# A decoder kernel on eight cores: Pool's weight splits ordered behind the norms, and five pieces of work moved

## The chip, the cores and the metric

One Trainium2 chip, eight cores. Each core computes one of the eight sequences of the batch, with all the weights; the cores exchange nothing. The metric is the device time in microseconds of the slowest core. Three runs of the kernel before gave 384.45, 384.87 and 386.84 us, median 384.87.

TensorE (PE) multiplies matrices, its weight loads are listed as PEld. VectorE (DVE), ScalarE (ACT) and GpSimd (POOL, in the text Pool) work element by element, each through its own list of instructions in order. SyncE (SP) issues the transfers. Engines wait for each other on semaphores.

## What is computed

Per core `x` is 256 tokens of 512 features, `ctx` another 256 x 512. The reference applies six blocks in a row, each on the normalised input and added back:

```
x = x + L0_attn(norm(x))      causal, 16 heads of 32
x = x + L0_xattn(norm(x), ctx)  attention over features: softmax(q^T k) v
x = x + L0_ffn(norm(x))       gated gelu, weights and activations cast to float8
x = x + L1_attn(norm(x))      not causal
x = x + L1_xattn(norm(x), ctx)  8 heads over feature rows
x = x + L1_ffn(norm(x))       experts
norm(x) = (x - mean) / sqrt(var + 1e-5)
L1_ffn: p = softmax(x gate_w^T); the two largest of 8 experts, weighted with p;
        each expert silu(x w1^T) * (x w2^T) @ w3^T, plus a shared one of double width
```

## The kernel before, in words

**Stages.** The six blocks are called attn0, feature, mlp, attn1, head and experts. Tokens lie on the 128 partitions in two tiles (NT = 2). A list of steps for each stage and engine (`PLANS`) is written out by hand and sets the order of all work; Pool has one list for the whole program. A step is a letter and numbers: in Pool's list `N3` is the power that makes 1/sqrt(var) of norm 3 (`norm_pool`), `L140` the first half of weight load 14 (`convert_pool`), `B` a bias addition, `C` the low part of a context tile, `S` the selection matrix, `G` the clearing of the gate rows.

**Two-part numbers.** Products that need more than bfloat16 keep a high and a low part of both factors: hi = bf16(a), lo = a - hi, and TensorE forms hi·hi, hi·lo and lo·hi. For weights ACT casts the high part (`convert_scalar`, L442) out of the staging buffer `stage`, and DVE (`convert_vector`, L453) or Pool (`convert_pool`, L464) subtracts. For float8 weights one cast is enough (ACT L444, DVE L456).

**Weights.** 30 loads go through three staging slots: 0 to 3 and 12 to 15 are attention weights (q, k, v, out), 4 to 11 the float8 ones, 16 to 29 the expert groups 0 to 13, of two hidden tiles each. SyncE issues load n once both halves of load n-3 are converted, since they share a slot. The two parts of the expert groups stand in a ring of four, groups 0 and 1 in `freg` and 2 and 3 in `wreg`, where the other weights stood before.

**A norm.** DVE takes the statistics of both tiles, Pool the power (L600), and DVE writes the two normalised tiles `y` (L594, `norm_vector`). In attn0, mlp, attn1 and experts TensorE transposes each tile (L617), ACT takes the high part and DVE the low part, and the first products follow. In feature and head ACT and DVE split `y` as it lies. While DVE works at a norm, TensorE runs dummy products (`H`, L611), twelve to a step.

**Around the change.** In attention, DVE's `S` steps take row maxima out of PSUM (L892, L896; in head L1387) and write their negative in two bf16 parts with two tiny instructions: L902 and L905, in head L1393 and L1396. TensorE transposes them (the `R` step, in head `r`), ACT copies the rows behind the queries, and the exponentials follow (`B`, in head `t`). In the experts stage DVE first splits the gate weights (`w`, L1579 and L1581), then takes the low parts of the transposed tiles (L1585). The selection matrix of zeros and ones, which spreads a gate weight over an expert's rows, is made by Pool in the place of `ctx` in memory, so it waits until both context tiles are split.

Of the kernel before, what the change touches and what calls it, by code (L numbers as in the profile page):

```python
# [1780 lines left out]
```

## Time and profile before

| | |
|---|---|
| median of 3 runs | 384.87 us (384.45 to 386.84) |
| the profiled execution, slowest core | span 383.4 us (cores 377.5 to 383.4) |
| PE busy | 323.9 us (84%), 2664 matmuls |
| DVE busy | 248.9 us (65%) |
| ACT busy | 191.2 us (50%) |
| Pool busy | 84.6 us (22%), 68 instructions |
| chain that ended last, by engine | PE 63%, DVE 18%, DMA 7%, ACT 5%, POOL 3%, issue 2% |

The norms of the six stages write their tiles from 6.87, 79.26, 99.61, 139.09, 202.43 and 250.39 us on, and the experts' last product ends near 379.5. So the last stage takes a third of the span.

How to read it: an engine's busy share is a mean over stages that are bound by different things. The chain of waits goes back from the last instruction to what released it; a line with a large share of it and little work of its own is worth a look.
### The profile page before, as it was taken

Reading aid. Unit: us, or ns where it says so; the run is one execution under the profiler, and the core shown is the slowest. Engines: PE = TensorE matmul, PEld = TensorE weight load, DVE = VectorE, ACT = ScalarE, POOL = GpSimd, SP = SyncE. Lnnn points to the kernel's source line nnn. Section 1 sums busy time; section 2 is a strip of 40 time slices with the busy share of each in tenths; the row PEclk is TensorE's granted clock in tenths of the full one; section 3 lists DMA queues with packets and bytes.
Section 4 is the critical chain, followed back from the end, with each engine's and each line's share of the span. In section 5 each row is a group of like instructions: output and inputs, shape, how many; then the busy total and the mean of one; then the engine's idle time right before and its main releaser. Section 6 shows DMA issues by size and latency. Waiting matters only on the chain.

```text
span 383.4 us, 6649 instructions; the slowest of 8 cores (377.5 to 383.4 us)
## 1 busy us (share of the span) xinstructions
PE 323.9 (84%) x2664; PEld 216.6 (56%) x2680; DVE 248.9 (65%) x430; ACT 191.2 (50%) x292; POOL 84.6 (22%) x68
## 2 busy tenths in 40 slices
PE   2289699879497848999899898934999999999996
PEld 2267466443486347766465232433868677876773
DVE  2357589847829772776858987695146596754563
ACT  1645477748038662336737877311147547535330
POOL 5491001006910059300000000094000000006500
PEclk9999899989889896999999999985999999999999
DMA  7989989694500007800000000026502646761001
GB/s 167 339 230 300 279 251 300 209 251 191 206 2 0 3 0 246 257 2 2 1 2 2 0 2 1 2 82 174 239 2 84 188 143 246 251 203 42 2 0 55
DMA packets 10846, 47.46 MB, mean 124 GB/s; under 512 B 1584, under 2 KB 1584, under 8 KB 10816
## 3 DMA queue, kind: packets, MB, share of 16 engines
q1 hardware_dynamic: 10816, 47.04, 38.6%
q8 instruction: 21, 0.34, 0.4%
q14 instruction: 9, 0.07, 0.1%
HBM read 45.64 MB, written 0.52 MB: 120 GB/s over the span
## 4 chain that ended last, share of the span: by engine, by line
PE 63%; DVE 18%; DMA 7%; ACT 5%; POOL 3%; issue 2%; SPq 1%; ACTq 0%; DVEq 0%; POOLq 0%
PE bank L1507 20%; PE bank L1520 9%; PE bank L671 5%; DVE sb_y L594 4%; DMA sb_stage<-mlp_w 4%; PE bank L1311 4%; PE bank L697 4%; PE bank L775 3%; DMA sb_stage<-attn_w 3%; PE bank L1127 2%; POOL sb_wreg L464 2%; PE bank L788 2%; PE bank L611 2%; PE bank L1306 2%; PE bank L1115 2%
## 5 line engine op out<-in xcount | busy, mean ns | idle before, releaser
L464 POOL TENSOR_TENSOR sb_wreg<-sb_stage,sb_wreg 128x1024 bf16<-128x1024 f32 (+1 forms) x16 | 38.2, 2408 | 100.8 <-ACT sb_wreg L442 100.8
L1507 PE MATMUL bank<-sb_yhi_reg,sb_freg 128*128 128x256 bf16 x256 | 47.4, 282 | 6.1 <-DVE sb_ylo_reg L1585 6.1
L442 ACT CAST sb_wreg<-sb_stage 128x1024 bf16<-128x1024 f32 (+1 forms) x28 | 33.4, 1229 | 21.2 <-DMA sb_stage<-attn_w 12.1
L1507 PE MATMUL bank<-sb_ylo_reg,sb_freg 128*128 128x256 bf16 x128 | 36.1, 282 | 0.0
L600 POOL TENSOR_TENSOR sb_rstd<-sb_var,sb_neghalf 128x2 f32<-128x2 f32 x6 | 4.2, 697 | 137.0 <-DVE sb_var L591 137.0
L1507 PE MATMUL bank<-sb_yhi_reg,sb_wreg 128*128 128x256 bf16 x192 | 33.8, 273 | 0.0
L697 PE MATMUL bank<-sb_yhi_reg,sb_wreg 128*128 128x256 bf16 x128 | 25.8, 295 | 7.5 <-DVE sb_ylo_reg L867 7.2
L1507 PEld LDWEIGHTS bank<-sb_yhi_reg,sb_freg 128*128 128x128 bf16 x256 | 25.9, 101 | 10.9 <-DVE sb_ylo_reg L1585 6.5
L617 PE MATMUL bank<-sb_ident,sb_y 128*128 128x128 f32 x32 | 7.6, 392 | 22.5 <-DVE sb_y L594 22.5
L1507 PE MATMUL bank<-sb_ylo_reg,sb_wreg 128*128 128x256 bf16 x96 | 26.2, 273 | 0.0
L1555 ACT ACTIVATE sb_work<-bank 128x256 f32<-128x256 f32 x28 | 10.6, 380 | 30.9 <-PE bank L1507 30.9
L671 PE MATMUL bank<-sb_split,sb_place 128*96 128x256 bf16 x128 | 20.2, 289 | 6.1 <-DVE sb_split L872 4.7
L611 PEld LDWEIGHTS bank<-sb_ident 128*128 128x128 bf16 x384 | 23.9, 103 | 2.3 <-issue 1.4
L611 PE MATMUL bank<-sb_ident 128*128 128x128 bf16 x384 | 24.7, 228 | 0.0
L442 ACT CAST sb_freg<-sb_stage 128x1536 bf16<-128x1536 f32 x16 | 23.0, 1470 | 0.6 <-DMA sb_stage<-moe_w 0.4
L453 DVE TENSOR_TENSOR sb_freg<-sb_stage,sb_freg 128x1536 bf16<-128x1536 f32 x10 | 17.5, 1755 | 8.6 <-ACT sb_freg L442 8.6
L594 DVE TENSOR_SCALAR sb_y<-sb_x,sb_mv,sb_rstd 128x512 f32<-128x512 f32 x12 | 19.4, 1660 | 4.9 <-POOL sb_rstd L600 4.9
L1561 ACT CAST sb_work<-sb_work 128x256 bf16<-128x256 f32 x28 | 11.1, 402 | 22.5 <-DVE sb_work L1641 19.5
L1520 PE MATMUL bank<-sb_freg,sb_work 128*128 128x512 bf16 x92 | 20.8, 379 | 0.2
L1387 DVE TENSOR_REDUCE sb_rowmax<-bank 128x1 f32<-128x512 f32 x32 | 20.0, 682 | 1.5 <-PE bank L1284 1.4
L1641 DVE TENSOR_TENSOR sb_work<-sb_work,bank 128x256 f32<-128x256 f32 x28 | 11.7, 420 | 13.8 <-PE bank L1507 13.3
L1507 PEld LDWEIGHTS bank<-sb_yhi_reg,sb_wreg 128*128 128x128 bf16 x192 | 18.8, 98 | 3.0
(186 smaller groups left out, 734.2 us busy)
## 6 DMA issues: line engine op xcount, KB each, us to landing
sb_stage<-moe_w SPq DMA_DIRECT2D x28, 768.0 KB, 6.7
sb_stage<-mlp_w SPq DMA_DIRECT2D x16, 768.0 KB, 9.9
sb_stage<-attn_w SPq DMA_DIRECT2D x16, 512.0 KB, 8.4
sb_x<-x SPq DMA_DIRECT2D x2, 256.0 KB, 3.2
sb_bias_v<-attn_bv SPq DMA_DIRECT2D x1, 512.0 KB, 11.0
sb_bias_o<-attn_bo SPq DMA_DIRECT2D x1, 512.0 KB, 13.1
sb_selreg<-ctx SPq DMA_DIRECT2D x1, 512.0 KB, 14.1
sb_ct<-ctx_t SPq DMA_DIRECT2D x1, 512.0 KB, 9.1
```

The costliest lines, as they stand in the source:

```text
L442: nc.scalar.copy(there[0], whole).then_inc(s.hi[n], 1)
L453: nc.vector.tensor_tensor(there[1], whole, there[0], ALU.subtract).then_inc(s.lo[n % SLOTS][part], 1)
L464: nc.gpsimd.tensor_tensor(there[1], whole, there[0], ALU.subtract).then_inc(s.lo[n % SLOTS][part], 1)
L594: nc.vector.tensor_scalar(m.y[:, i, :], m.x[:, i, :], m.mv[:, i, 0:1], m.rstd[:, i:i + 1], ALU.subtract, ALU.mult).then_inc(s.y_ready, 1)
L611: nc.tensor.matmul(bank[:, 0:P], m.ident16[:, :], m.ident16[:, :], start=True, stop=True)
L671: ins = nc.tensor.matmul(out, stat, mov, start=(n == 0), stop=(n == len(terms) - 1))
L697: ins = nc.tensor.matmul(bank[:, 0:S], stat, mov, start=(c == 0 and n == 0), stop=(c == KC - 1 and n == 2))
L1311: ins = nc.tensor.matmul(dst[32 * r:32 * r + 32, :], stat(r), h.prob[:, k, r, :], start=(k == 0), stop=(k == KC - 1))
L1387: nc.vector.tensor_reduce(m.rowmax[:, half, at:at + 1], h.A[n % 3][:, :], AX.X, ALU.max).then_inc(s.ha_free, 1)
L1507: ins = nc.tensor.matmul(bank[t % 2][:, 0:S], w[which][:, c, :], y[:, c, :], start=(c == 0 and k == 0), stop=(c == KC - 1 and k == 2))
L1520: ins = nc.tensor.matmul(x.O[i][:, :], hid[t % 4][:, rows], w3[w], start=(t == 0 and k == 0), stop=(t == TILES - 1 and k == 2))
L1641: nc.vector.tensor_tensor(x.hid[t % 4], scaled, x.H2[b][:, 0:S], ALU.mult).then_inc(s.hid_ready, 1)
```

## The change

Pool gets a step `y`, which only waits: after the power of norm 1 for the low parts of the feature tiles, after norm 3 for the normalised tiles, after norm 4 for the low parts of the head tiles, after norm 5 for the normalised tiles. `S` moves from behind norm 2 to before norm 1, in attn0; ACT's cast of the second context tile (`c1`) moves forward with it. The low parts of expert groups 1 and 2 (loads 17 and 18) move from behind norm 5 to behind norm 4, and those of group 3 (load 19) from DVE in head to Pool. ACT's casts of load 17 move from head to the end of attn1. DVE's split of the gate weights moves from experts to attn0, with memory of its own. The q and k biases get a semaphore of their own.

```diff
@@ PLANS["attn0"], ACT
-... P12 P02 R00 Z020 L041 P03
+... P12 P02 R00 Z020 c1 L041 P03
-Z131 B210 B211 c1 R30 L080 R31 ...
+Z131 B210 B211 R30 L080 R31 ...
@@ PLANS["attn0"], DVE
-S20 V0 L070 L061 L071 Q0 S21 ...
+S20 V0 L070 L061 L071 w Q0 S21 ...
@@ PLANS["attn1"], ACT
-... C1 R30 R31 B300 B301 B310 B311 C2 C3 L180 L181
+... C1 L170 R30 R31 B300 B301 L171 B310 B311 C2 C3 L180 L181
@@ PLANS["head"], ACT
-t0F t10 t11 L170 r11 ... t1F L171
+t0F t10 t11 r11 ... t1F
@@ PLANS["head"], DVE
-s18 s19 s1A s1B s1C s1D s1E s1F L190 q0 L191 q1
+s18 s19 s1A s1B s1C s1D s1E s1F q0 q1
@@ PLANS["experts"], DVE
-N w T0 T1 m00 ...
+N T0 T1 m00 ...
@@ Signals, load_sync
+        self.bias_qk_in = sem("bias_qk_in")
-    sp.dma_start(m.bias_qk[:, :, :], dram["attn_bqk"]).then_inc(s.bias_in, 16)
+    sp.dma_start(m.bias_qk[:, :, :], dram["attn_bqk"]).then_inc(s.bias_qk_in, 16)
@@ attention_scalar, step P
-            act.wait_ge(s.bias_in, 48)
+            act.wait_ge(s.bias_qk_in, 16)
@@ attention_vector, step V
+            if layer == 0:
+                v.wait_ge(s.bias_in, 32)
@@ new step of Pool
+def norm_done_pool(pool, nc, m, s, norm):
+
+    if norm == NORM["head"]:
+        pool.wait_ge(s.hy_lo, NT)
+    elif norm == NORM["feature"]:
+        pool.wait_ge(s.fy_lo, NT)
+    else:
+        pool.wait_ge(*y_tile_ready(s, norm, NT - 1))
@@ moved out of expert_vector
+def gate_weights_vector(v, nc, m, s):
+
+    v.wait_ge(s.gate_w_in, 16)
+    nc.vector.tensor_copy(m.gw16[:, 0], m.gate_w[:, :, :]).then_inc(s.gw_parts, 1)
+    v.wait_ge(s.gw_parts, 1)
+    nc.vector.tensor_tensor(m.gw16[:, 1], m.gate_w[:, :, :], m.gw16[:, 0], ALU.subtract).then_inc(s.gw_parts, 1)
```

What it does to the lists is seen in three places. First Pool from the context split in attn0 to the splits of norm 1 (`selreg` is the selection matrix, `hi12` the high part of load 12). Before:

```order
L982 TENSOR_TENSOR sb_c_lo<-sb_selreg,sb_c_hi 128x512 [waits context_hi]
L600 TENSOR_TENSOR sb_rstd<-sb_var,sb_neghalf 128x2 [waits bn_done]
L464 TENSOR_TENSOR sb_wreg<-sb_stage,sb_wreg 128x1024 [waits hi12] x2
L464 TENSOR_TENSOR sb_wreg<-sb_stage,sb_wreg 128x1024 [waits hi13] x2
L600 TENSOR_TENSOR sb_rstd<-sb_var,sb_neghalf 128x2 [waits bn_done]
L567 MEMSET sb_selreg 128x2816 [waits context_lo]
L569 AFFINE_SELECT sb_selreg<-sb_selreg 128x2816 [waits zeroed]
L572 AFFINE_SELECT sb_selreg<-sb_selreg 128x2816 [waits zeroed]
```

Now:

```order
L996 TENSOR_TENSOR sb_c_lo<-sb_selreg,sb_c_hi 128x512 [waits context_hi]
L569 MEMSET sb_selreg 128x2816 [waits context_lo]
L571 AFFINE_SELECT sb_selreg<-sb_selreg 128x2816 [waits zeroed]
L574 AFFINE_SELECT sb_selreg<-sb_selreg 128x2816 [waits zeroed]
L602 TENSOR_TENSOR sb_rstd<-sb_var,sb_neghalf 128x2 [waits bn_done]
L466 TENSOR_TENSOR sb_wreg<-sb_stage,sb_wreg 128x1024 [waits hi12,fy_lo]
L466 TENSOR_TENSOR sb_wreg<-sb_stage,sb_wreg 128x1024 [waits hi12]
L466 TENSOR_TENSOR sb_wreg<-sb_stage,sb_wreg 128x1024 [waits hi13] x2
L602 TENSOR_TENSOR sb_rstd<-sb_var,sb_neghalf 128x2 [waits bn_done] x2
```

The three selection instructions stand right behind the context split, the two powers of norms 2 and 3 have nothing between them, and the first split behind norm 1 also waits for the low tiles (`fy_lo`).

Second Pool at norms 4 and 5, in head and experts. Before:

```order
L600 TENSOR_TENSOR sb_rstd<-sb_var,sb_neghalf 128x2 [waits bn_done] x2
L464 TENSOR_TENSOR sb_freg<-sb_stage,sb_freg 128x1536 [waits hi17]
L464 TENSOR_TENSOR sb_wreg<-sb_stage,sb_wreg 128x1536 [waits hi18]
L464 TENSOR_TENSOR sb_freg<-sb_stage,sb_freg 128x1536 [waits hi17]
L464 TENSOR_TENSOR sb_wreg<-sb_stage,sb_wreg 128x1536 [waits hi18]
L1663 MEMSET sb_work 128x256
```

Now:

```order
L602 TENSOR_TENSOR sb_rstd<-sb_var,sb_neghalf 128x2 [waits bn_done]
L466 TENSOR_TENSOR sb_freg<-sb_stage,sb_freg 128x1536 [waits hi17,hy_lo]
L466 TENSOR_TENSOR sb_freg<-sb_stage,sb_freg 128x1536 [waits hi17]
L466 TENSOR_TENSOR sb_wreg<-sb_stage,sb_wreg 128x1536 [waits hi18] x2
L466 TENSOR_TENSOR sb_wreg<-sb_stage,sb_wreg 128x1536 [waits hi19] x2
L602 TENSOR_TENSOR sb_rstd<-sb_var,sb_neghalf 128x2 [waits bn_done]
L1679 MEMSET sb_work 128x256 [waits y_ready]
```

Six halves stand between the two norms, where none stood, and only the clearing of the gate rows is left behind norm 5.

Third ACT at the end of attn1 (`qreg` the row copies, `work` the exponentials). Before:

```order
L843 CAST sb_heads_hi<-sb_work 128x256 [waits heads_ready]
L828 COPY sb_qreg<-bank 2x2x256 [waits mrow_full] x2
L837 ACTIVATE sb_work<-bank 128x512 [waits b_full,pv_done] x4
L843 CAST sb_heads_hi<-sb_work 128x256 [waits heads_ready] x2
L442 CAST sb_wreg<-sb_stage 128x1536 [waits o_full,w_in0_0]
```

Now:

```order
L855 CAST sb_heads_hi<-sb_work 128x256 [waits heads_ready]
L444 CAST sb_freg<-sb_stage 128x1536 [waits mo_full,w_in2_0]
L840 COPY sb_qreg<-bank 2x2x256 [waits mrow_full] x2
L849 ACTIVATE sb_work<-bank 128x512 [waits b_full,pv_done] x2
L444 CAST sb_freg<-sb_stage 128x1536 [waits mo_full,w_in2_1]
L849 ACTIVATE sb_work<-bank 128x512 [waits b_full,pv_done] x2
L855 CAST sb_heads_hi<-sb_work 128x256 [waits heads_ready] x2
L444 CAST sb_wreg<-sb_stage 128x1536 [waits o_full,w_in0_0]
```

One cast of group 1 stands before the last row copies, the other in the middle of the last four exponentials.

## Rows read from the trace of the kernel before

**Rows 1.** Spans of the cores: span and mean granted clock.

```profile
core 6: 383.4 us, clock 0.949
```

**Rows 2.** Stretches: length, busy time (count) of PE, PEld, DVE, ACT, POOL; clock, DMA.

```profile
107.20:111.00 3.80, 3.80 (x29) 3.05 (x27) 0.69 (x1) 0.59 (x1) 0.10 (x1) 0.74 0.02 4
146.50:150.00 3.50, 3.48 (x17) 2.50 (x18) 0.21 (x1) 0.47 (x1) 3.50 (x2) 0.50 0.88 356
264.20:269.50 5.30, 5.27 (x25) 3.66 (x26) 0.00 (x0) 0.38 (x1) 0.00 (x0) 0.50 0.99 310
269.50:379.50 110.00, 109.53 (x862) 82.36 (x869) 63.26 (x116) 50.04 (x79) 12.55 (x4) 1.00 0.35 118
```

**Rows 3.** Timeline of DVE at the norms: start, duration (us), line, operation.

```profile
79.26 1.00 DVE L594 TENSOR_SCALAR sb_y<-sb_x,sb_mv,sb_rstd 128x512 f32<-128x512 f32 x2 [0.82 <-POOL sb_rstd L600]
...
99.61 5.29 DVE L594 TENSOR_SCALAR sb_y<-sb_x,sb_mv,sb_rstd 128x512 f32<-128x512 f32 x2 [0.80 <-POOL sb_rstd L600]
...
139.09 4.59 DVE L594 TENSOR_SCALAR sb_y<-sb_x,sb_mv,sb_rstd 128x512 f32<-128x512 f32 x2 [0.81 <-POOL sb_rstd L600]
...
250.39 6.54 DVE L594 TENSOR_SCALAR sb_y<-sb_x,sb_mv,sb_rstd 128x512 f32<-128x512 f32 x2 [0.80 <-POOL sb_rstd L600]
...
259.95 3.02 DVE L1581 TENSOR_TENSOR sb_work<-sb_gate_w,sb_work 128x32 bf16<-128x32 f32 x1
```

**Rows 4.** Timeline of Pool.

```profile
65.07 1.16 POOL L982 TENSOR_TENSOR sb_c_lo<-sb_selreg,sb_c_hi 128x512 bf16<-128x512 f32 x1 [33.68 <-ACT sb_c_hi L976]
...
89.94 8.51 POOL L464 TENSOR_TENSOR sb_wreg<-sb_stage,sb_wreg 128x1024 bf16<-128x1024 f32 x4 [10.72 <-ACT sb_wreg L442]
...
99.52 2.44 POOL L567 MEMSET sb_selreg<- 128x2816 bf16 x1
102.04 2.59 POOL L569 TENSOR_SCALAR_AFFINE_SELECT sb_selreg<-sb_selreg 128x2816 bf16<-128x2816 bf16 x1
...
147.71 6.14 POOL L464 TENSOR_TENSOR sb_freg<-sb_stage,sb_freg 128x1536 bf16<-128x1536 f32 x2
153.82 2.48 POOL L947 TENSOR_TENSOR sb_x<-sb_x,sb_bias_o 128x512 f32<-128x512 f32 x2
```

**Rows 5.** Timeline of DVE inside the stages.

```profile
41.44 0.96 DVE L456 CAST sb_freg<-sb_stage 128x1536 fp8e4<-128x1536 f32 x1 [3.65 <-DMA sb_stage<-mlp_w]
...
65.32 0.93 DVE L902 TENSOR_SCALAR sb_negmax<-sb_rowmax 128x4 bf16<-128x4 f32 x1
...
89.89 0.68 DVE L1043 TENSOR_REDUCE sb_small<-bank 128x1 f32<-128x512 f32 x1
...
157.66 0.17 DVE L902 TENSOR_SCALAR sb_negmax<-sb_rowmax 128x4 bf16<-128x4 f32 x1
...
211.07 0.17 DVE L1393 TENSOR_SCALAR sb_negmax<-sb_rowmax 128x8 bf16<-128x8 f32 x1
```

**Rows 6.** Timeline of TensorE at the starts of stages.

```profile
81.55 0.38 PE L996 MATMUL bank<-sb_yhi_reg,sb_c_lo 128*128 128x512 bf16 x1 [2.19 <-DVE sb_ylo_reg L1039]
...
102.39 1.09 PE L617 MATMUL bank<-sb_ident,sb_y 128*128 128x128 f32 x4 [3.31 <-DVE sb_y L594]
...
146.52 0.37 PE L697 MATMUL bank<-sb_yhi_reg,sb_wreg 128*128 128x256 bf16 x1 [0.32 <-DVE sb_ylo_reg L867]
...
253.84 0.63 PE L617 MATMUL bank<-sb_ident,sb_y 128*128 128x128 f32 x4 [2.69 <-DVE sb_y L594]
```

**Rows 7.** Timeline of ACT.

```profile
20.98 0.47 ACT L818 ACTIVATE sb_split<-bank,sb_bias_qk 128x256 bf16<-128x256 f32 x1 [1.56 <-DMA sb_bias_o<-attn_bo]
...
37.69 1.48 ACT L444 ACTIVATE sb_freg<-sb_stage 128x1536 fp8e4<-128x1536 f32 x1 [0.71 <-DMA sb_stage<-mlp_w]
...
190.00 2.30 ACT L837 ACTIVATE sb_work<-bank 128x512 f32<-128x512 f32 x4
```

**Rows 8.** Two lines of DVE: count, shortest/median/longest in ns, first and last start.

```profile
L905 DVE SCALAR_TENSOR_TENSOR sb_negmax<-sb_rowmax,sb_negmax x16: 165/166/168, 31.4 to 188.1; 128x4 bf16<-128x4 f32 x16
...
L1645 DVE TENSOR_TENSOR sb_work<-sb_work x28: 407/418/1989, 279.6 to 376.1; 128x256 bf16<-128x256 f32 x28
```

More of the change, by code:

```diff
@@ L107 @@
         "ACT": """
-L000 L010 L011 T0 T1 L020 L001 L021 P10 P00 P11 P01 Z000 L030 L031 c0 Z101 Z110 Z111 P12 P02 R00 Z020 L041 P03
+L000 L010 L011 T0 T1 L020 L001 L021 P10 P00 P11 P01 Z000 L030 L031 c0 Z101 Z110 Z111 P12 P02 R00 Z020 c1 L041 P03
 L040 Z021 R01 Z120 L050 B000 B001 R10 B010 R11 B011 B100 R20 Z030 B101 B110 B111 Z031 P13 C0 Z130 B200 B201 R21
-Z131 B210 B211 c1 R30 L080 R31 B300 B301 B310 B311 C1 C2 L090 C3 L110 L100 L101 L111
+Z131 B210 B211 R30 L080 R31 B300 B301 B310 B311 C1 C2 L090 C3 L110 L100 L101 L111
 """.split(),
@@ L113 @@
 N T0 T1 L000 L001 P10 P00 P11 P01 Z001 Z010 Z100 L030 S00 S01 P12 P02 Z011 L031 L051 S10 P03 V1 S11 Z121 L060
-S20 V0 L070 L061 L071 Q0 S21 P13 C0 Q1 S30 S31 L081 Q2 C1 C2 Q3 C3 L091 A
+S20 V0 L070 L061 L071 w Q0 S21 P13 C0 Q1 S30 S31 L081 Q2 C1 C2 Q3 C3 L091 A
 """.split(),
@@ L163 @@
 y0 y1 z00 L190 z02 L191 z10 z11 r00 z12 z13 t00 t01 t02 t03 t04 t05 t06 r01 t07 t08 t09 t0A t0B t0C t0D r10 t0E
-t0F t10 t11 L170 r11 t12 t13 t14 t15 t16 t17 t18 t19 t1A t1B t1C t1D t1E t1F L171
+t0F t10 t11 r11 t12 t13 t14 t15 t16 t17 t18 t19 t1A t1B t1C t1D t1E t1F
 """.split(),
@@ L190 @@
         "Pool": """
-I M N0 L010 L011 K L020 L021 B0 C0 C1 N1 L120 L121 L130 L131 N2 S N3 L140 L141 L150 L151 L160 L161 B1 N4 N5 L170
-L180 L171 L181 G L270 L271 L280 L281
+I M N0 L010 L011 K L020 L021 B0 C0 C1 S N1 y1 L120 L121 L130 L131 N2 N3 y3 L140 L141 L150 L151 L160 L161 B1 N4 y4
+L170 L171 L180 L181 L190 L191 N5 y5 G L270 L271 L280 L281
 """.split(),
@@ L237, in __init__ @@
         self.gate_w = sb("gate_w", [P, KC, E], F32)
+        self.gw16 = sb("gw16", [P, 2, KC, E], BF16)
         self.bn = sb("bn", [P, NT, 6], F32)
@@ L929, in attention_vector @@
     steps = {"N": lambda: norm_vector(v, nc, m, s, a.norm), "S": maxima, "Q": normalise, "C": lower_heads,
-             "A": add_output}
+             "A": add_output, "w": lambda: gate_weights_vector(v, nc, m, s)}
     for item in order(a.name, "DVE"):
@@ L943, in bias_pool @@
     if layer == 0:
-        pool.wait_ge(s.bias_in, 48)
+        pool.wait_ge(s.bias_in, 32)
     pool.wait_ge(*y_tile_ready(s, norm, NT - 1))
@@ L1444, in __init__ @@
         self.row = work[:, 3600:3600 + 4 * NT].rearrange("p (k i) -> p k i", k=4)
-        self.gw16 = work[:, 3616:3616 + KC * E].bitcast(BF16).rearrange("p (w c e) -> p w c e", w=2, c=KC)
+        self.gw16 = m.gw16[:, :, :, :]
         self.comb_t = work[:, 4096:4096 + S // 2].bitcast(BF16)
@@ L1575, in wide @@
         return a.unsqueeze(2).to_broadcast([P, NT, E])
-    def gate_weights():
-        v.wait_ge(s.gate_w_in, 16)
-        nc.vector.tensor_copy(x.gw16[:, 0], m.gate_w[:, :, :]).then_inc(s.gw_parts, 1)
-        v.wait_ge(s.gw_parts, 1)
-        nc.vector.tensor_tensor(x.gw16[:, 1], m.gate_w[:, :, :], x.gw16[:, 0], ALU.subtract).then_inc(s.gw_parts, 1)
     def turned(i):
@@ L1650, in add_output @@
             nc.vector.tensor_tensor(m.x[:, i, :], m.x[:, i, :], x.O[i][:, :], ALU.add).then_inc(s.x_done, 1)
-    steps = {"N": lambda: norm_vector(v, nc, m, s, x.norm), "w": gate_weights, "T": turned, "g": gate_step,
+    steps = {"N": lambda: norm_vector(v, nc, m, s, x.norm), "T": turned, "g": gate_step,
              "m": hidden, "l": lower_hidden, "A": add_output}
```

6 lines of the change are left out of this document (3 added, 3 removed).

## The prediction, made before the changed kernel was timed

> **What bounds the kernel now.** I read the spans of the cores first: the slowest, core 6, spans 383.4 us [rows 1]. That is 1.5 us under the median of the three runs (384.87). The sum below is made against the span and carried to the median, so 1.5 us of launch and end stay as they are.
>
> Next I read the table by stretches. In the last one, 269.5 to 379.5, TensorE is busy 109.53 of 110.00 us at clock 1.00 [rows 2]: the experts stage is bound by TensorE, so what counts there is when it starts and at which clock. Ahead of it lies a stretch of 5.3 us at clock 0.50, and ahead of that one TensorE's wait for the normalised tiles.
>
> Third, the DVE timeline at the norms [rows 3]. Two normalising instructions (L594) take 1.00 us together in the feature stage. They take 5.29 in the feed-forward stage, 4.59 in the second attention and 6.54 in the experts stage. The split of the gate weights (128x32) is two instructions of this kind, the second 3.02 us, and they end 6.1 us after the tiles. In the Pool timeline of the same moments [rows 4], Pool is idle in the feature stage, and in the others it runs instructions of 2.2 to 3.1 us back to back (at the experts norm four weight halves, 12.5 us). So each of these DVE instructions lasts about one Pool instruction: a DVE instruction that arrives while Pool runs is held until it ends, then goes, and the next one is held again. All of it lies on the path: TensorE waits for the tiles.
>
> Not every DVE instruction is held. A reduction out of PSUM keeps its 0.68 us at 89.89, where Pool is splitting [rows 5, 4]. A cast or tensor_scalar from SBUF is held even when tiny: L902 with four elements a partition takes 0.93 us at 65.32 instead of 0.17, and ends with the Pool instruction of 65.07 [rows 5, 4]. A tensor_tensor with both inputs in SBUF is held too: the 28 L1645 last 0.42 us at the median and up to 1.99 [rows 8], the long ones beside Pool's last weight splits.
>
> **The change, part by part.**
>
> *Feed-forward start.* Nothing is left on Pool behind norm 2. The tiles take 1.00 instead of 5.29: 4.3 won. TensorE then idles about 1 us before the transposes instead of 3.31 [rows 6]. After the 2.19 us of idling at 81.55 and the 3.31 at 102.39 it worked at the low level (1.2 GHz; the four transposes at 102.39 last 1.09, those at 253.84, at 2.4 GHz, 0.63); gaps of up to 0.8 us in this trace leave it high. I take high, the nearer end. Then the transposes behind the second tile last 0.63 and not 1.09, and the stretch 107.2 to 111.0, granted 0.74, is 1.0 shorter [rows 2]. With the warm-up matmuls that is 0.7 + 1.0. Sum -6.0; with a low clock -3.5, since the first transposes are no longer hidden behind the held tile.
>
> *Second attention start.* Pool now waits for both tiles: 4.59 becomes 1.00, of which 0.4 is lost because both transposes follow each other: -3.2. The gap before them is about 1.5 us and another follows, so I leave the low clock of 146.5 to 150.0 [rows 2] where it is; if it goes, 1.7 more. In return Pool's four splits of 2.1 to 2.2, two of 3.07 and two bias additions of 1.24 [rows 4] start 1.1 later against work that starts 3.2 earlier. L902 of the first scores (157.66, 0.17) [rows 5] moves to about 154.5, into the last split (ending near 155.0), and its partner L905 behind the next instruction, to 156.3. That is 1.6 late, of which the order on TensorE hides some: +1.0. Together -2.2 (between -5.8 and 0).
>
> *First attention: selection matrix and context split.* The second context tile's cast (0.62 on ACT) goes into the 0.71 idle at 37.69 [rows 7]. Pool then runs its 1.15 us subtraction and the three selection instructions of 2.44, 2.59 and 2.60 from about 38.5 to 46. In there DVE has L456 at 41.44 [rows 5], which is what the chain of waits runs through. Held to the end of the first affine select: +2.5. Then L902 (43.5 before, behind four reductions) is held by the second one: +1.5. Given back: the 0.76 of L902 at 65.32, some 0.2 of ACT. Net +3.0; between +1.5 (Pool half an instruction earlier) and +4.0. The gate split adds two DVE instructions of some 0.1 to 0.2, beside 0.27 of idle: 0.1, inside the rounding.
>
> *q/k bias alone.* ACT waits 1.56 us for the last bias at 20.98 [rows 7]. TensorE's first product ends about 20.2, so 0.6 can be won, but DVE stands 3.65 us waiting for a weight transfer before 41.44 [rows 5], which was issued behind Pool's split and not behind the bias. Worth 0; if that transfer came earlier, 0.6. The new wait on the other two biases costs nothing, for those had landed by 20.98.
>
> *End of second attention.* ACT now casts expert group 1 there, two halves of about 1.48, as the cast of the same size at 37.69 [rows 7]. The first stands before two row copies, with some 0.3 us of idling to fill, the second between the four last exponentials (2.30 from 190.00). Their end goes from 192.3 to 194.4: +2.1. TensorE's last sums wait for them, and the output products follow at once, with no slack. If ACT found room for one, +1; if both count, +3. The load itself is issued once Pool has split load 14, near 145, forty us earlier, so its 6.7 us are hidden.
>
> *Head.* Pool runs six halves of 3.07 [rows 4] from 205.0 on, when the low parts of the tiles are done, to 223.5. The reductions are free of it, but after every eight come L1393 (tiny tensor_scalar) and L1396 (tiny, two SBUF inputs) [rows 5]. L1393 at 211.07 meets the end of the second half; L1396 is held by all of the third: +3.0. The next pair starts near 219.8 and is through at 223.6, when Pool ends, instead of 217.2 (L1393 came at 216.86 there): +6.4. If the first pair just misses an edge, it is 6.1 and then 6.6, so the sum hardly depends on it. TensorE has its row transposes in order behind these and waits twice 3 us, so some work behind goes at the low clock: +1.0. What leaves the stage (two DVE subtractions, two ACT casts of group 1) stands beside TensorE work there: 0. Together +7.4; between +0.5 and +9.
>
> The row for L1396's kind alone would say otherwise: sixteen L905 last 165 to 168 ns, two of them near Pool instructions [rows 8]. By it the second of each pair is free, and the sum would be 368.7. But both near ones began just after Pool had ended (that at 66.29 behind the one of 65.07 and 1.16 us [rows 4]), so I go by L1645. The Trainium skill (SBUF — State Buffer, Who interferes with whom) states that a DVE instruction with two SBUF inputs contends with a GpSimd instruction that reads SBUF; by that rule the second of each pair is held, and the sum would be 376.1.
>
> *Experts start.* The tiles end at 251.4 instead of 256.9, and the 6.1 of gate split is gone. In the second attention TensorE's product started 2.83 behind the second tile [rows 3, 6]; with 0.63 transposes for 1.09 that is 2.3 to 2.4. So the first product goes from 264.2 [rows 2] to 253.7: -10.5. Idling before it is about 1.3 us instead of some 6, so the 5.27 us of matmuls at clock 0.50 [rows 2] take half: -2.6. Sum -13.1 (-10 to -13.5). The experts' own path is unchanged, and loads 20 to 22, issued so far when Pool had split groups 1 and 2 behind norm 5, come in the head stage.
>
> Sum: +3.0 - 6.0 - 2.2 + 2.1 + 7.4 - 13.1 = -8.8, hence **376.1**.
>
> **Rivals.**
> 1. *Tiny instructions with two inputs are not held.* For it: rows 8. Against: L1645 and the gate split's second instruction. Head +0.5, second attention 0.5 less: **368.7**. Chance 0.22.
> 2. *The clock falls at the stage starts all the same.* For: the gap of 2.19 sufficed, and gaps of 1.0 to 1.5 don't occur as such. Against: all gaps below 0.8. Feed-forward 2.5 and experts 2.6 dearer: **381.2**. Chance 0.16.
> 3. *Slower: Pool's moved splits hold the reductions as well.* Then DVE gets one instruction per Pool instruction in the head: six in 18.5 us, which costs 18.5 - 6 x 0.61 = 14.8 and not 7.4; in the first attention 7.7 - 1.2 = 6.5 and not 4.0. That gives **386.0**. It decides from 8.8 us of additional holding on. Against it: the reduction at 89.89. Chance 0.05.
>
> My forecast has 0.55, and 0.02 is for none of these. The range takes rivals 1 and 2 and the bounds of the head: 367.5 to 381.5. A measurement here can tell about 1% (3.8 us) from nothing: faster than 381.0 are nearly all of the forecast, rival 1 and half of rival 2, 0.83; within 1% 0.14; slower 0.03.
>
> **What would show it.** L594 at 0.5 to 0.6 us in all six norms, and the gate split well under 1 us; TensorE's first experts product 2.3 to 2.4 behind the tile at clock 1.00. In the head L1393 or L1396 at up to 3 us for two pairs, with TensorE waiting before the row transposes. L456 near 41 us at 2 to 3.5 us. ACT's group-1 cast between the last exponentials, the output products 2 us later against the stage's start. I am wrong if the head grows by less than 3 us, if clock 0.50 stands at the start of the experts, or if the first attention doesn't grow.

## The result

The changed kernel takes 381.37 us at the median of four runs (379.76 to 382.58), the kernel before 384.66 beside it: ratio 0.9889, 95% interval 0.9849 to 0.993. So the gain is about 1%, 3.3 us. The prediction said 8.8; it has the direction right and the size wrong by more than half. The measured time is next to rival 2's 381.2, but by chance: rival 2's mechanism, the low clock at the starts of the feed-forward and experts stages, did not occur.

Times and stages are compared between executions in which neither die of the chip ran slower than the other.

The profiled execution took 379.76 us, its slowest core spans 377.7. Before, the slowest core had 383.4 [rows 1], but that core was an outlier: the medians over the eight cores are 378.9 before and 377.05 after. I therefore compare stages by medians. A stage runs from the start of one norm's power on Pool (L600, now L602) to the next one's; the first starts with the span, the last ends with it.

| us | attn0 | feature | mlp | attn1 | head | experts |
|---|---|---|---|---|---|---|
| before | 75.70 | 19.58 | 39.47 | 63.25 | 47.98 | 133.72 |
| changed | 79.54 | 20.44 | 33.88 | 65.15 | 57.11 | 120.64 |
| difference | +3.8 | +0.9 | -5.6 | +1.9 | +9.1 | -13.1 |
| forecast | +3.0 | 0 | -6.0 | -0.1 | +7.4 | -13.1 |

The two big gains came, and more than expected was given back. Four cores of the changed kernel take 33.5 and 65.9 us for the feed-forward and the second attention, the other four 34.3 to 34.7 and 64.2 to 64.4, so the medians 33.88 and 65.15 lie between two groups. The section on the prediction says what tells them apart.

The page after is that of core 1: DVE has 13 us less to do (nothing is held at the norms, and the low part of group 3 is Pool's now, while other instructions are held elsewhere); in the clock's row slices of 6 to 8 stand where the second attention ends and the head runs.

```profile
span 376.6 us, 6670 instructions; the slowest of 8 cores (375.2 to 377.7 us)
...
PE 326.3 (87%) x2680; PEld 214.7 (57%) x2680; DVE 236.1 (63%) x428; ACT 191.6 (51%) x292; POOL 90.7 (24%) x70
...
PEclk9789899989998999899889768999999999999999
```

Timeline of DVE in the changed kernel (start, duration, line), core 6, at norms 2, 3 and 5, then in the first attention and the head; the last line is Pool's, four of its six splits in the head:

```profile
101.27 1.00 DVE L596 TENSOR_SCALAR sb_y<-sb_x,sb_mv,sb_rstd 128x512 f32<-128x512 f32 x2 [0.81 <-POOL sb_rstd L602]
...
134.72 1.00 DVE L596 TENSOR_SCALAR sb_y<-sb_x,sb_mv,sb_rstd 128x512 f32<-128x512 f32 x2 [0.80 <-POOL sb_rstd L602]
...
257.81 1.00 DVE L596 TENSOR_SCALAR sb_y<-sb_x,sb_mv,sb_rstd 128x512 f32<-128x512 f32 x2 [0.80 <-POOL sb_rstd L602]
...
39.85 1.73 DVE L458 CAST sb_freg<-sb_stage 128x1536 fp8e4<-128x1536 f32 x1 [2.60 <-DMA sb_stage<-mlp_w]
...
42.67 1.32 DVE L916 TENSOR_SCALAR sb_negmax<-sb_rowmax 128x4 bf16<-128x4 f32 x1
...
56.20 0.19 DVE L1590 TENSOR_TENSOR sb_gw<-sb_gate_w,sb_gw 128x32 bf16<-128x32 f32 x1
...
209.34 0.17 DVE L1407 TENSOR_SCALAR sb_negmax<-sb_rowmax 128x8 bf16<-128x8 f32 x1
209.55 2.99 DVE L1410 SCALAR_TENSOR_TENSOR sb_negmax<-sb_rowmax,sb_negmax 128x8 bf16<-128x8 f32 x1
...
219.56 2.13 DVE L1407 TENSOR_SCALAR sb_negmax<-sb_rowmax 128x8 bf16<-128x8 f32 x1
221.73 0.17 DVE L1410 SCALAR_TENSOR_TENSOR sb_negmax<-sb_rowmax,sb_negmax 128x8 bf16<-128x8 f32 x1
...
209.42 12.24 POOL L466 TENSOR_TENSOR sb_wreg<-sb_stage,sb_wreg 128x1536 bf16<-128x1536 f32 x4
```

The three norms that took 5.29, 4.59 and 6.54 [rows 3] take 1.00, and the gate split's second instruction 0.19 instead of 3.02. In exchange two instructions in the first attention, two in the head and the first pair of tiny instructions in the second attention (shown with e8_pairs) are held. The held ones end with an instruction of Pool: 209.55 + 2.99 is 212.5, where the first of the four splits ends, and 219.56 + 2.13 is 221.7, where the last one does.

The stretches of the same core (length; PE, PEld, DVE, ACT, POOL busy; clock; DMA) show what was not foreseen. At 42 to 50, 184 to 192 and 214 to 229 us the granted clock is 0.56 to 0.63: mostly the lower of TensorE's two levels, 1.2 GHz instead of 2.4. Before, the clock was 1.00 from 157.9 to 222, in which the second attention's end and the head's first half lay. The last three rows take a closer look: the clock is 0.50 in 152 to 155, and at the end of the second attention it falls at 186.

```profile
42.00:46.00 4.00, 1.36 (x8) 1.21 (x9) 3.11 (x7) 0.23 (x1) 3.93 (x2) 0.58 1.05 218
46.00:50.00 4.00, 4.00 (x31) 3.36 (x30) 2.95 (x8) 3.24 (x5) 0.59 (x1) 0.56 0.84 289
...
184.00:192.00 8.00, 5.73 (x45) 2.45 (x43) 2.18 (x5) 4.30 (x7) 0.00 (x0) 0.63 0.01 2
...
214.00:222.00 8.00, 6.67 (x17) 1.78 (x17) 6.69 (x10) 5.37 (x10) 7.66 (x3) 0.61 0.84 226
222.00:229.00 7.00, 6.66 (x27) 1.82 (x27) 5.30 (x10) 3.99 (x6) 0.00 (x0) 0.61 0.53 190
...
152.00:155.00 3.00, 3.00 (x13) 2.03 (x13) 2.53 (x6) 1.17 (x2) 0.73 (x1) 0.50 0.98 311
...
185.00:186.00 1.00, 0.47 (x3) 0.23 (x4) 0.34 (x2) 1.00 (x3) 0.00 (x0) 1.00 0.00 0
186.00:187.00 1.00, 0.44 (x2) 0.02 (x1) 0.00 (x0) 1.00 (x1) 0.00 (x0) 0.51 0.00 0
```

TensorE's timeline shows what came ahead of each: it stood 4.08 us, then 2.01 behind the first pair of the second attention, then 0.99 and 0.84 at that stage's end, then 2.84 and, from 220.6 on, some 1.3 in the head. The wait of 1.41 before 187.85 began only at 186.4, when the clock was already low. The products behind are slow (L787, eight in 1.08 to 1.11 us). In the first attention the wait is not new: before, core 6 stood 3.21 us at that place, with a stretch at the low clock behind it, and the other seven cores 2.12 us or less, with none.

```profile
44.64 1.09 PE L683 MATMUL bank<-sb_split,sb_place 128*96 128x256 bf16 x4 [4.08 <-DVE sb_split L884]
...
151.58 0.39 PE L753 MATMUL bank<-sb_ident,sb_negmax 128*2 128x128 bf16 x4 [2.01 <-DVE sb_negmax L919]
...
183.75 0.38 PE L753 MATMUL bank<-sb_ident,sb_negmax 128*2 128x128 bf16 x4 [0.99 <-ACT sb_qreg L840]
...
185.51 0.93 PE L767 MATMUL bank<-sb_qreg,sb_kreg 98*128 98x256 bf16 x4 [0.84 <-ACT sb_work L849]
187.85 1.08 PE L787 MATMUL bank<-sb_work 128*32 128x256 f32 x8 [1.41 <-ACT sb_work L849]
...
212.59 0.61 PE L1307 MATMUL bank<-sb_ident,sb_negmax 128*2 128x128 bf16 x8 [2.84 <-DVE sb_negmax L1410]
...
261.13 0.28 PE L1521 MATMUL bank<-sb_yhi_reg,sb_freg 128*128 128x256 bf16 x1 [1.57 <-DVE sb_ylo_reg L1601]
```

### The profile page after: what moved, and what is told of

It is laid out like the page before. It is cut to its first block, busy times and chain, and to the rows that moved or that the text cites. A ratio compares the mean times of both kernels' runs of the same rounds, so it can differ in the third digit from the quotient of the medians.

```text
span 376.6 us, 6670 instructions; the slowest of 8 cores (375.2 to 377.7 us)
## 1 busy us (share of the span) xinstructions
PE 326.3 (87%) x2680; PEld 214.7 (57%) x2680; DVE 236.1 (63%) x428; ACT 191.6 (51%) x292; POOL 90.7 (24%) x70
## 4 chain that ended last, share of the span: by engine, by line
PE 62%; DVE 12%; issue 10%; DMA 7%; ACT 4%; POOL 3%; SPq 1%; ACTq 0%; POOLq 0%; DVEq 0%
PE bank L1521 20%; PE bank L1534 9%; PE bank L683 5%; PE bank L1325 4%; DMA sb_stage<-mlp_w 4%; PE bank L787 3%; DMA sb_stage<-attn_w 3%; PE bank L623 3%; PE bank L709 2%; PE bank L1320 2%; POOL sb_wreg L466 2%; PE bank L800 2%; PE bank L767 2%; DVE sb_rowmax L1401 2%; PE bank L1298 2%
## 5 line engine op out<-in xcount | busy, mean ns | idle before, releaser
L466 POOL TENSOR_TENSOR sb_wreg<-sb_stage,sb_wreg 128x1024 bf16<-128x1024 f32 (+1 forms) x18 | 43.7, 2453 | 100.2 <-ACT sb_wreg L444 99.1
L1521 PE MATMUL bank<-sb_yhi_reg,sb_freg 128*128 128x256 bf16 x256 | 44.9, 273 | 1.6 <-DVE sb_ylo_reg L1601 1.6
L602 POOL TENSOR_TENSOR sb_rstd<-sb_var,sb_neghalf 128x2 f32<-128x2 f32 x6 | 4.2, 697 | 148.3 <-DVE sb_var L593 148.3
L1521 PE MATMUL bank<-sb_ylo_reg,sb_freg 128*128 128x256 bf16 x128 | 34.9, 273 | 0.0
L1521 PE MATMUL bank<-sb_yhi_reg,sb_wreg 128*128 128x256 bf16 x192 | 33.8, 273 | 0.0
L709 PE MATMUL bank<-sb_yhi_reg,sb_wreg 128*128 128x256 bf16 x128 | 24.4, 286 | 7.9 <-DVE sb_ylo_reg L879 7.9
L623 PEld LDWEIGHTS bank<-sb_ident 128*128 128x128 bf16 x384 | 22.6, 100 | 2.2 <-issue 1.4
L1401 DVE TENSOR_REDUCE sb_rowmax<-bank 128x1 f32<-128x512 f32 x32 | 20.4, 684 | 5.4 <-PE bank L1298 5.4
L623 PE MATMUL bank<-sb_ident 128*128 128x128 bf16 x384 | 23.4, 222 | 0.0
L1375 ACT ACTIVATE sb_work<-bank 128x512 f32<-128x512 f32 x32 | 17.8, 596 | 8.4 <-PE bank L1320 7.8
L1534 PE MATMUL bank<-sb_freg,sb_work 128*128 128x512 bf16 x96 | 21.7, 379 | 0.0
L849 ACT ACTIVATE sb_work<-bank 128x512 f32<-128x512 f32 (+1 forms) x32 | 16.5, 544 | 8.4 <-PE bank L767 5.4
L683 PEld LDWEIGHTS bank<-sb_split,sb_place 128*96 128x96 bf16 x128 | 14.2, 130 | 11.3 <-DVE sb_split L884 6.1
```

Of the source, the lines that this page charges most:

```text
L466: nc.gpsimd.tensor_tensor(there[1], whole, there[0], ALU.subtract).then_inc(s.lo[n % SLOTS][part], 1)
L623: nc.tensor.matmul(bank[:, 0:P], m.ident16[:, :], m.ident16[:, :], start=True, stop=True)
L683: ins = nc.tensor.matmul(out, stat, mov, start=(n == 0), stop=(n == len(terms) - 1))
L709: ins = nc.tensor.matmul(bank[:, 0:S], stat, mov, start=(c == 0 and n == 0), stop=(c == KC - 1 and n == 2))
L849: nc.scalar.activation(a.prob[:, g % 2, k, 2 * pair:2 * pair + 2, q0:S], a.B[k][:, :].rearrange("p (j n) -> p j n", j=2)[:, :, q0:S], ACT.Exp,
L1375: nc.scalar.activation(h.prob[:, k, r, :], h.B[i % 2][:, :], ACT.Exp, scale=h.scale).then_inc(s.h_exp, 1)
```

## The experiments

Two theories: (A) the losses are what the moved work costs at its new place, by holding DVE or by standing in ACT's order; (B) beside that, TensorE's waits there are followed by stretches at the low clock, which cost as much again. Stage lengths are medians over the cores, as above. For most kernels there are only one or two times, so the stage lengths carry the verdict.

**Pool's head splits undone** (e2_head_back): the splits of groups 1 and 2 stand behind norm 5's tiles, that of group 3 is on DVE again.

```diff
@@ Pool
-N4 y4 L170 L171 L180 L181 L190 L191 N5 y5 G ...
+N4 N5 y5 L170 L180 L171 L181 G ...
@@ PLANS["head"], DVE
-s1E s1F q0 q1
+s1E s1F L190 q0 L191 q1
```

> One part of the change undone: expert groups 1 and 2 are split by Pool behind norm 5 again (but behind its tiles), group 3's low part by DVE in head. Stage lengths are from one norm's power on Pool to the next, median of the eight cores; before: head 48.0, experts 133.7; changed kernel: 57.1 and 120.6. My theory (Pool's splits hold the tiny two-input instructions behind the row maxima, and the clock falls while TensorE waits): head 48.0, experts 120.6, all other stages as in the changed kernel, so about 9 us faster than it (372). Rival A, the 9.1 us in head come from what was moved on ACT and DVE or from the transfers of loads 20 to 22: head stays above 55. Rival B, the splits have to hold something wherever they are: experts grows by 6 to 9 us.

Head 57.11 to 47.98, the length of before to a hundredth; experts 120.63, unchanged; time 370.2. (That is 11.2 less than the changed kernel. The first attention and the feature stage, which the edit does not touch, are 1.1 and 0.9 shorter in this execution.) So the move into the head cost 9.1 us and bought nothing: behind the tiles of norm 5 the four splits hide as well as in the head.

**ACT's casts back in the head** (e3_head_act_back), on top of that.

```diff
@@ PLANS["attn1"], ACT
-C1 L170 R30 R31 B300 B301 L171 B310 B311
+C1 R30 R31 B300 B301 B310 B311
@@ PLANS["head"], ACT
-t11 r11 ... t1F
+t11 L170 r11 ... t1F L171
```

> As e2, and ACT's two casts of expert group 1 back from the end of attn1 to head. attn1 was 63.3 before and is 65.2 (median) in the changed kernel, though its start is some 4 to 6 us shorter. Theory: the casts between the last exponentials cost 2.1 by themselves and about 2.4 more because the clock falls to its low level in the gap of 1.4 us; so attn1 goes down by 4.6 to about 60.6 and L787's last 32 products run at full clock. Rival: only the 2.1 of waiting, attn1 63. Second rival: the loss stems from Pool's splits at the start of attn1, nothing changes. Head 48.0 to 48.3 either way.

Second attention 65.12 to 61.37, head still 47.98; time 366.85. The 65.12 is again a median between two groups: cores at 64.3 gain some 3, and cores at 65.9 to 66.2 gain 4.5 to 4.8, since all eight are now at 61.4 (60.6 was expected). So the casts and what follows them cost 3.75 on average. What is left, 63.25 to 61.37, is the start of the stage: -1.9, forecast -2.2; e8_pairs below shows what that small number is made of.

**Selection matrix behind norm 2's tiles** (e4_sel_mlp): the changed kernel, with `S` out of the first attention.

```diff
@@ Pool
-C1 S N1 y1 L120 L121 L130 L131 N2 N3 ...
+C1 N1 y1 L120 L121 L130 L131 N2 y2 S N3 ...
```

> The changed kernel with the selection matrix back behind norm 2, but behind its tiles (Pool waits for them first). attn0 is 79.5 in the changed kernel and was 75.7 before (medians of the cores). Theory: the three selection instructions hold DVE's float8 cast and the tiny instructions in attn0; without them attn0 is 75 to 76, L458 near 40 us takes 0.96 again, and the mlp stage stays at 33.5 to 34.7, since DVE has nothing to do there for the first 7 us after its tiles. Rival: attn0's 3.8 us come from the context cast or the gate split moved into it, or from a transfer that lands late: attn0 stays above 78. Second rival: mlp grows by 3 or more, since the selection reaches into DVE's work.

First attention 79.54 to 75.90, feed-forward 34.52 (seven cores at 34.4 to 34.6, one at 33.49, the two values of the changed kernel); time 376.06. The matrix costs 3.6 in the first attention and nothing measurable behind the tiles.

**The waits alone** (e1_waits_only): all three edits together. What remains of the change are Pool's waits behind the tiles, the gate split and the early cast of the second context tile in the first attention, and the bias signal.

> Only the waits for the tiles, the gate split in attn0, the context cast and the bias signal are kept; the selection matrix stands behind norm 2's tiles, the splits of groups 1 and 2 behind norm 5's, group 3 and ACT's casts where they were. Theory: gains of the starts without the costs: attn0 75.7, feature 20, mlp 33.9, attn1 60.6, head 48.0, experts 120.6; about 364, ratio to before 0.945 to 0.955. Rival A (the moves were needed, since behind norm 5 the splits make TensorE wait for group 1): experts 124 or more, about 368. Rival B (each stage's loss is the price of the earlier start, whatever is moved): time near 377.

364.52 and 364.86 us, stages 75.86, 19.59, 33.48, 61.39, 47.98 and 120.64. The same kernel again, with more times (e10_waits_again):

> The same kernel as e1_waits_only (waits y1, y2, y3, y5, gate split in attn0, bias signal; the splits of groups 1 and 2 behind norm 5, group 3 on DVE, ACT's group-1 casts in head), taken again with more rounds. Expected 364.5 +- 1 us, ratio to the kernel before 0.95 (0.94 to 0.955); second attention 61.4, head 47.98.

366.0 us, ratio to the kernel before 0.9499 (0.9477 to 0.9521), stages within 0.5 of those but for a feature stage of 20.43. The time is half a microsecond above the bound I had set. Without any of the moves of weight work the change is worth 5%, not 1%.

**The bias signal alone** (e7_bias_only), on the kernel before.

> The kernel before with the signal of its own for the q and k biases, nothing else. attn0 was 75.7 before (74.2 to 78.5 over the cores). Theory: ACT's first bias activation no longer waits 1.6 us, but DVE still waits for its float8 half near 40 us, so attn0 is 75 to 76.5 and the rest as before: head 48.0, experts 133.7, attn1 63.3. Rival: the earlier start carries through, attn0 74 or less.

385.08 beside 383.27 for the kernel before, first attention 76.05 against 75.70, a difference as between executions: worth 0, as forecast.

**Dummy products in TensorE's gaps** (e5_dummies at the end of the second attention, e9_head_dummies in the head, e11_attn0_dummies in the first attention, e12_all_dummies all of them). Nothing else changes: Pool and ACT work as in the changed kernel. Nothing reads the dummies.

```diff
@@ PLANS["attn1"], PE (h: 12 dummy products)
-W20 R30 W21 R31 B300 B301 B310 B311 W30
+W20 R30 W21 h R31 B300 B301 h B310 B311 h W30
@@ PLANS["head"], PE (D0, D1: 48 each)
-z12 s09 s0A r00 ... t06 s11 r01
+z12 s09 s0A D0 r00 ... t06 s11 D1 r01
@@ PLANS["attn0"], PE (d: 48)
-B000 P03 V1 R01 Z021
+B000 P03 V1 R01 d Z021
```

> The changed kernel with three times twelve dummy products in attn1, at the three places near its end where TensorE waits for ACT (before R31, before B310, before W30). They change nothing else. attn1 is 64.2 to 66.0 over the cores. Theory: of the 4 us that ACT's two casts cost there (e3), some 2 come from the clock, which falls in the gap of 1.4 us and stays low for the sums and the first output products; with the gap filled it stays high: attn1 62.5 to 63.5 (median) and granted clock 1.00 in the stretch of the last sums. Rival: the gap as such is the whole cost, the low clock is hidden behind DVE's reciprocal: attn1 stays at 65.

Second attention 61.94 (cores at 61.9 or 63.6; changed kernel 64.3 or 65.9): 2.3 to 2.4 less; time 376.95. ACT's casts are still where they were. In TensorE's timeline (core 1) the wait ahead of the sums is down to 0.88 and the sums run at full speed, and the clock of 184 to 192 is 1.00:

```profile
186.31 0.83 PE L623 MATMUL bank<-sb_ident 128*128 128x128 bf16 x12
188.03 0.64 PE L787 MATMUL bank<-sb_work 128*32 128x256 f32 x8 [0.88 <-ACT sb_work L851]
```

> The changed kernel with 48 dummy products before each of the two row transposes in head that wait for a held DVE instruction. head is 57.1 against 48.0 before. Theory: 6.6 of the 9.1 us are DVE being held, 2.5 are TensorE at its low clock behind its waits of 2.8 and 1.3 us; with dummies head is 54.5 to 55. Rival: the stage is bound by DVE's reductions there, the clock costs nothing: 57 as before, or more if the dummies come in the way.

Head 57.11 to 53.98, half a microsecond below what was expected, time 375.83. DVE's timeline now shows the second pair held too, since the reductions ahead of it come sooner; no core has a stretch at the low clock in the head any more. So 6.0 of the 9.1 is holding, for both pairs by their second instruction, and 3.1 was the clock:

```profile
206.64 0.17 DVE L1412 TENSOR_SCALAR sb_negmax<-sb_rowmax 128x8 bf16<-128x8 f32 x1
206.85 2.99 DVE L1415 SCALAR_TENSOR_TENSOR sb_negmax<-sb_rowmax,sb_negmax 128x8 bf16<-128x8 f32 x1
...
215.26 0.70 DVE L1412 TENSOR_SCALAR sb_negmax<-sb_rowmax 128x8 bf16<-128x8 f32 x1
215.99 3.02 DVE L1415 SCALAR_TENSOR_TENSOR sb_negmax<-sb_rowmax,sb_negmax 128x8 bf16<-128x8 f32 x1
```

> The changed kernel, with 48 dummy products of TensorE in the first attention, between the row transposes that end at 40.56 us and the product that waits 4.08 us for DVE (L683 at 44.64); nothing reads their result. Theory: of the 3.8 us by which the first attention grew, about 1.9 is the holding of L458 (1.73 for 0.96) and L916 (1.32 for 0.17), and about 1.9 the low clock that followed TensorE's gap (0.58 and 0.56 over 42 to 50 us). Expected: clock 1.00 in 42 to 50, L458 and L916 still held, the first attention from 79.5 to 77.3 to 78.0, time 378.5 to 380.5. Rival (the whole 3.8 is holding, and the low clock lies beside other waits): first attention within 0.5 of 79.5.

First attention 79.54 to 77.11, time 377.6, both a little below what was expected, clock 1.00 in the two stretches that had 0.58 and 0.56, while L458 and L916's kind are still held. The 2.4 is uncertain by about 1 us. The six kernels here with the changed first attention have medians of 78.4 to 79.6, and the two with dummy products 77.1 and 77.0, so the clock cost 1.3 to 2.6. Its DVE timeline, and the two stretches:

```profile
39.55 1.70 DVE L458 CAST sb_freg<-sb_stage 128x1536 fp8e4<-128x1536 f32 x1 [2.64 <-DMA sb_stage<-mlp_w]
...
42.34 1.32 DVE L919 TENSOR_SCALAR sb_negmax<-sb_rowmax 128x4 bf16<-128x4 f32 x1
```

```profile
42.00:46.00 4.00, 2.71 (x37) 2.49 (x35) 3.51 (x8) 0.99 (x2) 3.93 (x2) 1.00 0.94 256
46.00:50.00 4.00, 3.94 (x31) 2.37 (x31) 3.62 (x12) 3.46 (x6) 0.26 (x1) 1.00 1.02 302
```

> The changed kernel with dummy products in all three gaps (first attention as in e11_attn0_dummies, end of the second as in e5_dummies, head as in e9_head_dummies). Theory: the three terms that the prediction missed are one, the low clock behind gaps of TensorE that the change makes, and they add: first attention 77.3 to 78.0, second 61.9, head 54.0, so about 7.2 us less than the changed kernel, which took 381.4: 373 to 375.5, ratio to the kernel before 0.97 to 0.977. Rival (they don't add, since the chip gives back at one place what it is spared at another): 376 or more, with one of the three stages back at its length in the changed kernel.

371.78 us, ratio 0.9664 (0.9597 to 0.9731), faster than expected: first attention 76.97, head 53.98. The feature stage is 18.75 on five of the eight cores, where the changed kernel had 20.4 on seven; that is a further 1.7, not due to the dummies. The second attention reads 63.62, since six of the eight cores are now at the upper of its two values; 61.93 is the other, so the saving is the 2.3 again. The three add: 2.4 + 2.3 + 3.1 = 7.8 us of low clock in the changed kernel. Theory B holds for all three places. The low stretch at 152 to 155, in the middle of the second attention, is not among them: no dummies were put there, and the six cores at 63.6 still have it.

**Clearings in place of the head splits** (e6_memsets): Pool's six subtractions in the head are replaced by six byte clearings of about 2.6 us, which read nothing. The low parts of groups 1 to 3 are so left out.

```diff
     pool.wait_ge(s.hi[n], part + 1)
+    if MOE0 < n <= MOE0 + 3:
+        nc.gpsimd.memset(there[1].bitcast(mybir.dt.uint8), 0).then_inc(...)
+        return
```

> The changed kernel with Pool's six splits in head replaced by six clearings of the same destinations, byte by byte, so that each lasts some 2.7 us and reads nothing from SBUF; the low parts of expert groups 1 to 3 are thus left out of the result. Theory from the Trainium skill's rule (a two-input DVE instruction contends only with a GpSimd instruction that reads SBUF, a one-input one in the fast mode with any): L1407 is still held (up to 2.7), L1410 keeps 0.17 us; so head lasts 50 to 53 instead of 57.1. Rival: any Pool instruction holds both: L1410 takes 2 to 2.7 once, head 55 to 57. Second rival: a clearing holds nothing: head 48.

Head 51.46, time 373.73; one stretch at the low clock is left in the head, so not all of the 3.5 above 47.98 is holding. In DVE's timeline the one-input instruction of each pair is held until a clearing ends. The two-input one, held for 2.99 beside subtractions, is free: at 207.83 four clearings, 205.11 to 215.59, are under way (the last line). The one at 215.65 shows nothing, as Pool had finished.

```profile
205.97 1.83 DVE L1410 TENSOR_SCALAR sb_negmax<-sb_rowmax 128x8 bf16<-128x8 f32 x1
207.83 0.17 DVE L1413 SCALAR_TENSOR_TENSOR sb_negmax<-sb_rowmax,sb_negmax 128x8 bf16<-128x8 f32 x1
...
214.34 1.27 DVE L1410 TENSOR_SCALAR sb_negmax<-sb_rowmax 128x8 bf16<-128x8 f32 x1
215.65 0.17 DVE L1413 SCALAR_TENSOR_TENSOR sb_negmax<-sb_rowmax,sb_negmax 128x8 bf16<-128x8 f32 x1
...
205.11 10.48 POOL L467 MEMSET sb_wreg<- 128x3072 uint8 x4
```

By the Trainium skill (SBUF — State Buffer, Who interferes with whom) a two-input DVE instruction contends with a GpSimd instruction that reads SBUF and not with one that only writes it; the trace agrees, 2.99 against 0.17.

**Pool behind single pairs** (e8_pairs): the waits alone, and in the second attention each split of load 16 waits for one pair of DVE's tiny instructions, and the bias additions for a third.

```diff
@@ Pool
-L150 L151 L160 L161 B1
+L150 L151 s1 L160 s2 L161 s3 B1
+def pair_done_pool(pool, nc, m, s, n):
+    pool.wait_ge(s.negmax_ready, 2 * KC + n)
```

> e1_waits_only, and Pool's splits of load 16 in the second attention each wait for one pair of DVE's tiny instructions (L160 behind the first, L161 behind the second, the bias additions behind the third). Theory (holding by whole Pool instructions costs the pair time on TensorE's path): the first pair, 2.66 + 1.18 us in the changed kernel, falls to 0.17 + 0.17, none of the 16 pairs is longer than 0.2, the second attention goes from 61.4 to 58 to 59.5, and the time from 364.5 to 361.5 to 363. Rival (the pair's delay is covered by other work in TensorE's order): pairs short, second attention within 0.5 of 61.4, time within 1 of e10_waits_again. Second rival (the later splits delay SyncE's next loads or the bias additions): second attention longer than 61.9.

361.81 us (361.18 to 362.5), ratio 0.9393 (0.9372 to 0.9415), beside 366.0 for the waits alone on the same chip. Second attention 61.38 to 57.68, a little below the 58 to 59.5 expected, head 47.99. The first pair in the changed kernel (core 6), and here (core 3, at its own times):

```profile
147.65 2.66 DVE L916 TENSOR_SCALAR sb_negmax<-sb_rowmax 128x4 bf16<-128x4 f32 x1
150.35 1.18 DVE L919 SCALAR_TENSOR_TENSOR sb_negmax<-sb_rowmax,sb_negmax 128x4 bf16<-128x4 f32 x1
```

```profile
146.86 0.17 DVE L921 TENSOR_SCALAR sb_negmax<-sb_rowmax 128x4 bf16<-128x4 f32 x1
147.07 0.17 DVE L924 SCALAR_TENSOR_TENSOR sb_negmax<-sb_rowmax,sb_negmax 128x4 bf16<-128x4 f32 x1
```

3.5 us of holding removed gave 3.7: this pair lies on the path. The 3.7 has two parts, which other cores tell apart. With the pair held, one core of e1_waits_only has no stretch at the low clock in the second attention and takes 59.74. Six have one and take 61.36 to 61.40, and the one with two takes 62.98. In e8_pairs no core has one, and all take 57.67 to 57.70. So the held pair costs 2.1 by itself, as much as TensorE's wait of 2.01 behind it, and each low stretch 1.6. It is the fastest kernel of the study, 23 us under the one before.

## Why the prediction was wrong, step by step

- *Feed-forward start* (-6.0): right, -5.6. TensorE stood 1.23 us before the transposes and they ran at full speed, as chosen. *Experts start* (-13.1): right, -13.1; the first product came 2.3 behind the tile and the clock in 261.1 to 373.9 is 1.00. Rival 2, the clock at these two starts, did not come.
- *Start of the second attention* (-2.2): -1.9 (e3), near by luck, for two errors cancel. The step left the low clock of 146.5 to 150.0 where it was and took -3.2; in the changed kernel the clock of 146 to 150 is 1.00, and with the pair free the stage is 5.6 shorter than before (57.68 against 63.25, e8). The held pair was put at +1.0; it costs 2.1, and 1.6 more for the low stretch behind it.
- *q/k bias* (0): right (e7).
- *First attention* (+3.0): measured +3.8, of other parts. The holding was put at 4.0 less 1.0; DVE's two rows show 0.77 + 1.15 = 1.9, and with the clock kept high the stage is only 1.3 to 1.4 longer than before (e11, e12). The other 2.4 (1.3 to 2.6) is the low clock around TensorE's wait of 4.08 us, for which the step had nothing.
- *End of the second attention* (+2.1): the casts themselves were right. Without a low stretch the stage takes 61.94 with them (e5) and 59.74 without (one core of e1): 2.2. Missing was the low clock behind them, 2.3 (e5).
- *Head* (+7.4): measured +9.1. Of it 6.0 is holding (forecast 6.4) and 3.1 clock (forecast "+1.0"). Rival 1, the tiny two-input instructions free, is refuted by the 2.99, and rival 3 by the reductions, eight in 4.87 us beside Pool's splits.
- *Feature* (0): +0.9, not from the change. Cores take either 18.7 or 20.4 us for it; four of eight had the longer before, seven of eight after, and in the kernels made from the changed one, with the same feature stage, the medians lie between 18.7 and 20.4. The longer value is the clock too: in every kernel here each core above 20 has a stretch at the low clock in that stage, and none at 18.9 or less has.

So the step that failed is the clock's part in the sum. For the first attention, the end of the second and the head the forecast had 1.0 us; the runs show 7.8. In the middle of the second attention there is 1.6 more on four of the eight cores, 0.8 on average. Against that, the start of the second attention gained some 2.4 by a clock that the forecast left low, and holding in the first attention cost 1.6 less than forecast.

The fault in the reasoning stands in the prediction. From "gaps of up to 0.8 us leave it high" I asked of the stage starts whether their gap would be long, and named it as a rival at two of them. I did not ask it in the first attention or at the end of the second, where my own sum made TensorE wait longer, and in the head I put 1.0 for it. The sum by stages misses by 0.8 + 0.9 + 0.4 + 2.0 + 1.7 = 5.8 us, which is the difference between -8.8 and -3.0.

A smaller one: the sum was taken against core 6, which was 2.8 us above the median in the first attention (78.52 against 75.70) and had the long wait there already. The slowest cores alone, 383.4 and 377.7, would make the change look 3.8 us better than the medians do.

**Why cores take one or the other of two lengths.** It is the clock each time. In the changed kernel all eight cores wait the same 2.0 us for the pair of the second attention. The four with the feed-forward at 33.5 then have a stretch at the low clock and take 65.9; on the other four the clock stays at 1.00 and they take 64.3. Core 3, one of these, in the stretch behind its wait:

```profile
153.00:156.00 3.00, 3.00 (x19) 1.66 (x18) 2.13 (x5) 0.76 (x2) 0.32 (x1) 1.00 0.99 307
```

Not settled: why the same wait is followed by the low clock on one core and not on another.

## What to carry to other kernels

When work moves to a place where it delays an engine that feeds TensorE, price the wait twice: its length, and the half-speed stretch behind it (here 1.6 to 3.1 us a place, for waits of 0.8 to 4 us), and if the wait can't go, fill it with dummy products. Ask the same of waits that go away: the clock that comes back is part of the gain. Pool's long instructions are best released by a wait on the very DVE instruction that they would hold, not moved to another stage: the waits alone gave 5%, one more such wait 1%, and the moves took back 4%.

## What was not expected of the hardware

- The low clock does not need one long gap. On core 6 gaps of 0.99 and 0.84 us, one behind the other, were enough: the clock was 1.00 up to 186 and 0.51 in 186 to 187, before the gap of 1.41 began. Filling the three gaps kept it at 1.00. A gap of 1.56 us behind dense dummy products, at norm 3, was not followed by a fall (0.27 us for each L709).
- The length of a gap alone does not decide either: the same gap of 2.0 us was followed by the low clock on four cores of the changed kernel and not on the other four.
- A tiny one-input instruction (eight elements a partition) is held even by a clearing that reads nothing (1.83 us), while its two-input partner, 0.17 us, is free beside the next clearing.
- Relief at one place shifts what collides at the next: with the clock high in the head, the second pair fell into Pool's splits with its other instruction (3.02 instead of 2.13), and the stage was still shorter.
